# A four-layer graph network on one core: layer 2 takes 33 times 128 targets from strips with two gathered groups inside each, and layer 1's first strips are read ahead of layer 0's node stage

## The chip, the cores and the metric

The kernel runs on one core of one Trainium2 chip. The metric is the device time of one execution in microseconds. The kernel before takes 4623.02 us (median of three runs, 4621.28 to 4625.6).

## The reference

Four graph layers work on 6250 nodes with 64 features and 206250 directed edges, which are sorted by their target (`dst`). Each layer sums messages over the edges of a target and then updates every node with a residual and a layer norm:

```python
x = _layernorm(x + _L0_gnn_ref(x, ..., src, dst))                      # products of source and target features
x = _layernorm(x + _L1_gnn_ref(x, edge_index, ...))                    # msg = h[src] * norm, norm from degrees
x = _layernorm(x + _L2_gnn_ref(x, edge_index, edge_weight, ...))       # msg = dis[row] * ew * dis[col] * h[row]
x = _layernorm(x + _L3_gnn_ref(x, edge_index, edge_attr_32, ...))      # an MLP of every edge, then a sum
```

Layer 2 is the one in which each edge has a weight of its own: `out = segment_sum(norm * h[row], col)`, with `norm = dis[row] * ew * dis[col]`.

## The kernel before, in words

**Two ways to sum over edges.** The edges are padded to 206848 and cut into `NG` = 202 groups of 1024 in the order of their targets. A **gathered** group fetches the 1024 source rows from DRAM with eight indirect DMAs of 128 rows, all issued by GpSimd (POOL, `gather`, L672 to L676), and TensorE (PE) then adds them to a window of 38 targets by eight f32 matmuls with a one-hot matrix (`scatter`, L835 to L840). A **strip** is a dense matrix of all sources (49 blocks of 128) against a range of targets. It is built from slots: for each pair of targets a column of 128 slots holds the edges. VectorE (DVE) turns slot indices into one-hot matrices, PE multiplies them into PSUM, ScalarE (ACT) copies the result to SBUF, and PE then multiplies the node table by the strip.

**The order of the stages.** After a prelude (lists, degrees, slots) each layer has an edge stage and a node stage. Layer 0 builds 25 strips of 256 targets, uses each at once and writes it to DRAM (`adj`, 3136 KB each). Layer 1 has no weights, so it reads the same strips back, two at a time (a chunk, `chunks`, L425), and sums them (`sum_chunks`, L886); there are 12 chunks of two strips and one of a single strip, in two buffers of `strips`. The reads are issued by SyncE (SP) in `read_strips` (L534) once every batch of layer 0's node stage is stored and staged (L564). Layer 2 mixes the two ways. Layer 3 gathers all groups.

**Layer 2's edge stage.** The first `QUARTERS` = 29 times 128 targets come from weighted strips, the rest from gathered groups: group `G0` = 114 to the end, `NGATH` = 88 groups, of which edges that strips already hold get weight zero (L1419). A strip has eight units, numbered 0 to 7. For a unit DVE makes one mask, one one-hot and three products of the mask with the three bf16 parts of the weights (`mark_unit`, L1374 to L1387), PE makes it with 24 matmuls (`make_unit`, L909), and ACT copies it (L1112). Between the units PE also sums the strip before, one seventh of the 49 blocks after each unit but the first (`sum_quarter`, L921), and scatters one gathered group after units 1, 4 and 7 (`GROUPS_AFTER`, L130): three groups in each strip, 87 in the 29 strips, and one more behind the last strip (`REST`). DVE marks the next group's weights and adds the previous group's window at the same places (L1434 to L1440). All of it is in program order on each engine, with two buffers for units, strips and groups. Three strips are peeled, and the others run two in one turn of a loop (`quarters`, L454). A group's indices are loaded by SP when the group two before it has been scattered (L574, L575); POOL then issues its eight gathers (L688 to L692).

**What else stands on SP's queue around the change.** At the end of layer 0's edge stage SP issues the last strip's write, then the load of `XT` (the node features transposed, in the first quarter, and a little of the second, of the memory that `strips` uses, L560), then one table store for each of the ten node batches (L604, L605), each waited for before the next (L622), and only then layer 1's reads. ACT starts the node stage when the edge pass is done and `XT` is in (L1173 to L1175).

Of the kernel before, what the change touches and what calls it, by code (L numbers as in the profile page):

```python
# [105 lines left out]
def gnn_program(nc, x_nodes, x_t, src_cols, dst_cols, dst_first, w_cols, edge_t, weights, rows, out, n_nodes, n_edges):  # L106
# [21 lines left out]

    QUARTERS = NHS + 4
    GROUPS_AFTER = (1, 4, 7)  # L130
    PER = len(GROUPS_AFTER)
    DCUT = QUARTERS * P
    G0 = (DCUT * n_edges // n_nodes // GE - 4) // 2 * 2
    NGATH = NG - G0
# [9 lines left out]
    with ctx:  # L144
# [98 lines left out]
        with ExitStack() as late:  # L243
# [4 lines left out]
            front = sb_late("front", [P, NP])  # L248
            sb_late("under_lists", [P, late_bytes - NP * 4], mybir.dt.uint8)
            same_edge_i = sb_late("same_edge_i", [P, NG * TG], I32)  # L250
# [8 lines left out]
            with ExitStack() as weighed:  # L259
                def sb_weighed(name, shape, dt=F32):  # L260
                    return weighed.enter_context(nc.sbuf_tensor(name, shape, dt))

                strip_w1 = sb_weighed("strip_w1", [P, NH * P])
                w_parts = sb_weighed("w_parts", [P, 3, WCUT], BF16)
                w_lo = sb_weighed("w_lo", [P, 2, 4, P, 2], BF16)
                w_mark = sb_weighed("w_mark", [P, 4, CW, 2], BF16)
                w_hi = sb_weighed("w_hi", [P, 2, 3, 4, CW, 2], BF16)
# [228 lines left out]
        def _(sp):  # L496
# [36 lines left out]

            def read_strips():  # L534

                for c, b, _, halves in chunks(sp):
                    sp.wait_ge(chunk_summed, c + 1)
                    for h in range(halves):
                        sp.dma_start(strips[:, 2 * b + h, :, :].rearrange("p h d -> p (h d)"),
                                     adj[bass.ds(2 * c + h, 1), :, :].rearrange("o p f -> p (o f)"))\  # L540
                          .then_inc(strip_in[b], COLS)

            for layer in range(4):
# [4 lines left out]
                with sp.If(spread == 0):  # L548
                    if layer == 0:
# [10 lines left out]
                        sp.dma_start(XT[:, :], x_t).then_inc(xt_in, COLS)  # L560
                    if layer == 1:
                        for s in range(3):
                            sp.wait_ge(strip_out[s], (NHS // 3 + (s == 0) + 1) * COLS)
                        sp.wait_ge(staged[0], NBATCH)  # L564
                        read_strips()
                        sp.wait_ge(chunk_summed, CHUNKS + 3)
# [205 lines left out]
        def _(pe):  # L772
# [48 lines left out]

            pe.wait_ge(ld_w, 2 * COLS)
            mm(pair[0][0:D + 1, 0:D], wt("w2t_b2"), wt("w3b"), start=True, stop=True).then_inc(w23_mm, 1)

            pe.wait_ge(prepared, SPAN)
            pe.wait_ge(slots_kept, NHS // EB + 2)
            for k in range(2):
# [21 lines left out]
            for layer in range(4):  # L849
                with pe.If(spread == 0):  # L850
# [35 lines left out]
                    def sum_chunks():  # L886

                        for c, b, loaded, halves in chunks(pe):
# [4 lines left out]
                            for h in range(NH):  # L893
                                of_h = strips[:, 2 * b:2 * b + halves, h, :]
                                mm(sum_hm[b][:, 0:n].rearrange("p (k d) -> p k d", k=halves), xparts[:, h, 0:2 * D], of_h,  # L895
# [162 lines left out]
        def _(act):  # L1058
# [19 lines left out]
            for k in range(NHS // EB):  # L1078
                act.wait_ge(slots_turned, k + 1)
                for a in range(2):  # L1080
                    last = nc.scalar.activation(slot_t[:, (a * NHS + k * EB) * P:(a * NHS + (k + 1) * EB) * P], slot_banks[k % 2][a], copy)
                if 4 * k < WSTRIPS:
                    n = min(4 * P, WCUT - 4 * k * P)
                    to = slot_w[:, 4 * k * P:4 * k * P + n] if k < 3 else slot_w_rest[:, 0:n]
                    last = nc.scalar.activation(to, weight_banks[k % 2][:, 0:n], copy)
                last.then_inc(slots_kept, 1)
# [626 lines left out]
```

## Time and profile before

| | us |
|---|---|
| median of three runs | 4623.02 |
| lowest and highest | 4621.28, 4625.6 |
| the profiled execution's own time | 4624.19 |
| its span in the profile | 4622.4 |
| TensorE busy in it | 3105.5 (67%) |
| GpSimd busy | 2554.7 (55%) |
| VectorE busy | 2028.9 (44%) |
| ScalarE busy | 1209.0 (26%) |

The profiled execution lies 1.2 us above the median. Shares of busy time are averages over stages with different limits, so the stages are read one by one: layer 0's strips run to about 847 us, its node stage to about 975, layer 1's strips to 1261, its node stage to 1364, layer 2's edge stage to 2363, its node stage to about 2455, and layer 3 fills the rest.

### The profile page before, as it was taken

To read this page: it belongs to the slowest core of one execution; us is meant where nothing else is said; L and a number is where in the kernel's file an instruction comes from. 1 tells how busy PE (TensorE), PEld (TensorE's weight loads), DVE (VectorE), ACT (ScalarE), POOL (GpSimd) and SP (SyncE) were. 2 spreads that over 40 slices of the span, in tenths; PEclk is the share of its full clock that TensorE was granted. 3 is DMA by queue.
4 is the path that set the end of the run, shared out by engine and by line. 5 is a ranking of instruction groups with operands and counts; after the bars stand their busy time and mean duration, and the time that the engine had idled before them with its cause. 6 is when DMAs were issued, how large, how long until landed. Compare 5 with 4: busy or idle time off the path is not lost.

```text
span 4622.4 us, 84807 instructions
## 1 busy us (share of the span) xinstructions
PE 3105.5 (67%) x30072; PEld 2559.0 (55%) x30072; DVE 2028.9 (44%) x3694; ACT 1209.0 (26%) x1410; POOL 2554.7 (55%) x2548
## 2 busy tenths in 40 slices
PE   2348888769927788887875656656666666666666
PEld 1337777634527777777764444444444444444446
DVE  6988888420177767667752111111111111111115
ACT  0016666200011112111222222222222222222222
POOL 5100000230037777777757777777777777777771
PEclk6559999669958889888865555555555555555555
DMA  2114333247501111111122111111111111111120
GB/s 99 46 25 176 152 148 162 76 179 313 243 17 25 25 24 24 25 24 24 25 39 53 40 40 41 41 41 40 40 41 41 41 40 40 41 41 41 40 38 14
DMA packets 215861, 303.81 MB, mean 66 GB/s; under 512 B 139572, under 2 KB 168710, under 8 KB 209094
## 3 DMA queue, kind: packets, MB, share of 16 engines
q1 hardware_dynamic: 139048, 219.03, 13.3%
q0 software_dynamic: 76640, 82.73, 9.3%
q8 instruction: 78, 1.28, 0.1%
q14 instruction: 95, 0.78, 0.1%
HBM read 203.63 MB, written 97.94 MB: 65 GB/s over the span
## 4 chain that ended last, share of the span: by engine, by line
POOL 45%; issue 28%; PE 17%; DVE 6%; DMA 2%; POOLq 1%; ACT 0%; DVEq 0%; SPq 0%; ACTq 0%
POOL msg L674 42%; PE psum L872 3%; PE psum L895 3%; PE psum L897 3%; PE psum L859 3%; PE psum L857 3%; DVE oh_lo L1227 2%; DVE oh_hi L1347 1%; POOL ell_bf L657 1%; POOL c L711 1%; PE psum L924 1%; PE psum L1041 0%; DMA msg<-table,idx 0%; DMA front<-in_x_t 0%; DMA strips<-adj 0%
## 5 line engine op out<-in xcount | busy, mean ns | idle before, releaser
L674 POOL DMA_INDIRECT msg<-table,idx x2320 | 2294.9, 989 | 749.2 <-issue 738.4
L839 PE MATMUL psum<-onehot,act_in 128*64 128x38 f32 x3232 | 382.6, 304 | 469.9 <-ACT act_in L1127 469.9
L711 POOL TENSOR_TENSOR c<-c,minus_half 128x5 f32<-128x5 f32 (+1 forms) x70 | 89.2, 1288 | 1092.9 <-DVE c L1550 586.1
L839 PEld LDWEIGHTS psum<-onehot,act_in 128*64 128x64 f32 x3232 | 353.1, 220 | 500.7 <-ACT act_in L1127 500.7
L1464 DVE TENSOR_TENSOR act_in<-psum,msg 128x512 f32<-128x512 f32 x202 | 139.7, 692 | 1087.3 <-DMA msg<-table,idx 1087.3
L960 PE MATMUL psum<-ident,onehot 128*38 128x128 bf16 x1616 | 204.5, 307 | 338.6 <-DVE onehot L1459 338.6
L845 PE MATMUL psum<-Wt,edge_sb 128*128 128x256 f32 x808 | 419.3, 674 | 0.0
L1124 ACT ACTIVATE onehot_t<-psum 38x1024 bf16<-38x1024 bf16 x202 | 205.4, 1017 | 809.8 <-PE psum L960 809.8
L1102 ACT ACTIVATE strips_out<-psum 128x784 bf16<-128x784 f32 x400 | 325.8, 823 | 217.7 <-PE psum L872 216.2
L917 PE MATMUL psum<-w_hi,w_lo 128*128 128x98 bf16 x5568 | 330.7, 221 | 45.8 <-DVE w_hi L1385 30.9
L960 PEld LDWEIGHTS psum<-ident,onehot 128*38 128x38 bf16 x1616 | 157.5, 142 | 362.3 <-issue 362.3
L1385 DVE TENSOR_TENSOR w_hi<-w_mark,w_parts 128x784 bf16<-128x784 bf16 x696 | 351.9, 558 | 6.2 <-issue 6.2
L917 PEld LDWEIGHTS psum<-w_hi,w_lo 128*128 128x128 bf16 x5568 | 296.8, 105 | 72.9 <-issue 68.6
L972 PEld LDWEIGHTS psum<-q_win,onehot_t 38*128 38x128 bf16 x4848 | 245.9, 121 | 131.4 <-issue 131.4
L1330 DVE TENSOR_TENSOR accT<-accT,psum 64x38 f32 x290 | 53.3, 184 | 572.9 <-PE psum L839 572.6
L1127 ACT ACTIVATE act_in<-act_in 128x512 f32<-128x512 f32 x202 | 127.1, 629 | 655.5 <-DVE act_in L1464 655.5
L872 PE MATMUL psum<-oh_hi,oh_lo 128*128 128x98 bf16 x3200 | 219.5, 214 | 113.2 <-DVE oh_hi L1347 113.2
L857 PE MATMUL psum<-strips_out,xparts 128*128 128x256 bf16 x1225 | 289.8, 275 | 0.0
L859 PE MATMUL psum<-strips_out,xparts 128*128 128x256 bf16 x1225 | 289.8, 275 | 0.0
L845 PEld LDWEIGHTS psum<-Wt,edge_sb 128*128 128x128 f32 x808 | 237.3, 324 | 75.2 <-issue 38.7
L972 PE MATMUL psum<-q_win,onehot_t 38*128 38x64 bf16 x4848 | 276.1, 230 | 0.0
L1346 DVE TENSOR_TENSOR oh_lo<-iota_t,slot_t 128x2048 bf16<-128x2048 bf16 x200 | 243.9, 1219 | 55.2 <-issue 30.8
(211 smaller groups left out, 4817.8 us busy)
## 6 DMA issues: line engine op xcount, KB each, us to landing
adj<-strips_out SPq DMA_DIRECT2D x25, 3136.0 KB, 9.5
strips<-adj SPq DMA_DIRECT2D x25, 3136.0 KB, 16.8
msg<-table,idx POOLq DMA_INDIRECT x2320
edge_sb<-in_edge_t SPq DMA_DIRECT2D x202, 128.0 KB, 2.1
table<-tab SPq DMA_DIRECT2D x30, 160.0 KB, 2.0
idx<-in_src_cols SPq DMA_DIRECT2D x290, 4.0 KB
q_win<-q_parts_dram SPq DMA_DIRECT2D x202, 14.2 KB
q_parts_dram<-xparts SPq DMA_DIRECT2D x10, 240.0 KB, 2.4
```

What stands on the lines that cost most here:

```text
L674: pool.indirect_dma_start(out=buf[:, t, 0:D], out_offset=None, in_=rows_of, in_offset=bass.IndirectOffsetOnAxis(ap=at[:, t:t + 1], axis=0))\
L839: last = mm(to[b][0:m, :], src[:, t, 0:m], onehot[:, b, t, :], start=t == 0, stop=t == TG - 1)
L845: last = mm(zed[b][:, 4 * h:4 * h + 4, :].rearrange("p t d -> p (t d)"), edge_sb[:, b, h, :], wt("edge", P), start=h == 0, stop=stop, skip ...
L857: mm(strip_hm[b], xparts[:, h, 0:2 * D], of_h, start=h == 0, stop=h == NH - 1, skip_group_check=True)
L859: last = mm(strip_l[b], part_rows[:, (3 * h + 2) * D:(3 * h + 4) * D], of_h, start=h == 0, stop=h == NH - 1, skip_group_check=True)
L872: last = mm(to, oh_lo[:, k // 2 % 2, at // 2, :, at % 2], oh_hi[:, k // 2 % 2, at // 2, :, at % 2], start=t % 4 == 0, stop=t % 4 == 3, ski ...
L917: last = mm(to, w_lo[:, k % 2, t // 2, :, t % 2], w_hi[:, k % 2, p, t // 2, :, t % 2], start=t % 4 == 0 and p == 0, stop=t % 4 == 3 and p ...
L960: last = nc.tensor.transpose(oh_t[b][:, t * P:(t + 1) * P], onehot16[:, b, t, :], ident16[:, :])
L972: last = mm(zed[b][:, t, :], onehot_t[:, b, t * P:(t + 1) * P], q_win[:, b, p * D:(p + 1) * D], start=False, stop=p == 2, skip_group_check ...
L1102: nc.scalar.activation(strips_out[:, s, :, 16 * k:16 * (k + 1)].rearrange("p h (o d) -> p h o d", o=2), made_banks[k % 2][:, :, 0:4 * CW]. ...
L1346: tt(oh_lo[:, q % 2, :, :, :], iota_two(P), across(slot_t, at, P), ALU.is_equal)
L1385: last = tt(w_hi[:, of, p, :, :, :], w_mark[:, :, :, :], across(w_parts[:, p, :], u, CW, 8), ALU.mult)
```

## The change

The number of strips of layer 2 goes from 29 to 33, and the gathered groups inside each from three (after units 1, 4, 7) to two (after units 1 and 5). `G0` becomes 132, so `NGATH` falls from 88 to 70, and `REST`, the groups behind the last strip, goes from 1 to 4. The loop over pairs of strips makes 15 turns instead of 13. `WCUT` grows from 1856 to 2112 slot columns and `WSTRIPS` from 15 to 17, so that ACT's fourth copy is wider and there is a fifth; PE's wait for those copies goes ahead of the small product `w23`. `w_mark` moves to other memory.

For layer 1, the two buffers of `strips` change places, so that chunk 0 goes to the half that `XT` does not use. Its read is issued in layer 0's part of SP's queue, when the edge pass is done and all strips are written, ahead of the table stores. The other chunks are read where all were read before.

```diff
--- before.py
+++ after.py
@@ -126,11 +126,11 @@
 
 
 
-    QUARTERS = NHS + 4
-    GROUPS_AFTER = (1, 4, 7)
+    QUARTERS = NHS + 8
+    GROUPS_AFTER = (1, 5)
     PER = len(GROUPS_AFTER)
     DCUT = QUARTERS * P
-    G0 = (DCUT * n_edges // n_nodes // GE - 4) // 2 * 2
+    G0 = (DCUT * n_edges // n_nodes // GE - 3) // 2 * 2
     NGATH = NG - G0
     REST = NGATH - PER * QUARTERS
     WCUT = QUARTERS * (P // SUB)
@@ -246,7 +246,8 @@
 
             late_bytes = 2 * NHS * P * 2 + 2 * OH * TB * 2
             front = sb_late("front", [P, NP])
-            sb_late("under_lists", [P, late_bytes - NP * 4], mybir.dt.uint8)
+            w_mark = sb_late("w_mark", [P, 4, CW, 2], BF16)
+            sb_late("under_lists", [P, late_bytes - NP * 4 - 4 * CW * 4], mybir.dt.uint8)
             same_edge_i = sb_late("same_edge_i", [P, NG * TG], I32)
             sb_late("same_dst_rel", [P, NG * TG])
             same_src = sb_late("same_src", [P, 2 * NG * TG], BF16)
@@ -263,7 +264,6 @@
                 strip_w1 = sb_weighed("strip_w1", [P, NH * P])
                 w_parts = sb_weighed("w_parts", [P, 3, WCUT], BF16)
                 w_lo = sb_weighed("w_lo", [P, 2, 4, P, 2], BF16)
-                w_mark = sb_weighed("w_mark", [P, 4, CW, 2], BF16)
                 w_hi = sb_weighed("w_hi", [P, 2, 3, 4, CW, 2], BF16)
             act_in = sb_late("act_in", [P, 2, TG, D])
             edge_sb = sb_late("edge_sb", [P, 2, 2, P])
@@ -531,14 +531,21 @@
             sp.wait_ge(flag_ready, 1)
             spread = sp.value_load(flag_i[0:1, 0:1], min_val=0, max_val=1)
 
-            def read_strips():
-
-                for c, b, _, halves in chunks(sp):
-                    sp.wait_ge(chunk_summed, c + 1)
-                    for h in range(halves):
-                        sp.dma_start(strips[:, 2 * b + h, :, :].rearrange("p h d -> p (h d)"),
-                                     adj[bass.ds(2 * c + h, 1), :, :].rearrange("o p f -> p (o f)"))\
-                          .then_inc(strip_in[b], COLS)
+            def read_chunk(c, b, halves=2):
+
+                sp.wait_ge(chunk_summed, c + 1)
+                for h in range(halves):
+                    sp.dma_start(strips[:, 2 * (1 - b) + h, :, :].rearrange("p h d -> p (h d)"),
+                                 adj[bass.ds(2 * c + h, 1), :, :].rearrange("o p f -> p (o f)"))\
+                      .then_inc(strip_in[b], COLS)
+
+            def read_other_chunks():
+
+                with sp.Fori(0, CHUNKS // 2 - 1) as i:
+                    for n in range(2):
+                        read_chunk(2 * i + 1 + n, (1 + n) % 2)
+                read_chunk(CHUNKS - 1, 1)
+                read_chunk(CHUNKS, 0, 1)
 
             for layer in range(4):
                 if layer == 3:
@@ -558,11 +565,13 @@
                                          strips_out[:, s, :, :].rearrange("p h d -> p (h d)")).then_inc(strip_out[s], COLS)
                         sp.wait_ge(unit_made, NHS * UNITS + 4)
                         sp.dma_start(XT[:, :], x_t).then_inc(xt_in, COLS)
-                    if layer == 1:
+                        sp.wait_ge(pass_done, 1)
                         for s in range(3):
                             sp.wait_ge(strip_out[s], (NHS // 3 + (s == 0) + 1) * COLS)
+                        read_chunk(0, 0)
+                    if layer == 1:
                         sp.wait_ge(staged[0], NBATCH)
-                        read_strips()
+                        read_other_chunks()
                         sp.wait_ge(chunk_summed, CHUNKS + 3)
                         sp.dma_start(late_w, slot_w_dram).then_inc(lists_in, COLS)
                         sp.dma_start(dst_rel[:, :], rel_dram).then_inc(lists_in, COLS)
@@ -820,10 +829,10 @@
             mm(hist, zero16[:, :], zero16[:, 0:NB], start=False, stop=True).then_inc(hist_mm, 1)
 
             pe.wait_ge(ld_w, 2 * COLS)
+            pe.wait_ge(slots_kept, NHS // EB + 2)
             mm(pair[0][0:D + 1, 0:D], wt("w2t_b2"), wt("w3b"), start=True, stop=True).then_inc(w23_mm, 1)
 
             pe.wait_ge(prepared, SPAN)
-            pe.wait_ge(slots_kept, NHS // EB + 2)
             for k in range(2):
                 nc.tensor.transpose(pair[1][0:1, k * P:(k + 1) * P], span[:, 3 + k:4 + k], ident[:, :])\
                     .then_inc(span_turned, 1)
@@ -891,7 +900,7 @@
                             pe.nop(nofuse=True)
                             n = halves * HS
                             for h in range(NH):
-                                of_h = strips[:, 2 * b:2 * b + halves, h, :]
+                                of_h = strips[:, 2 * (1 - b):2 * (1 - b) + halves, h, :]
                                 mm(sum_hm[b][:, 0:n].rearrange("p (k d) -> p k d", k=halves), xparts[:, h, 0:2 * D], of_h,
                                    start=h == 0, stop=h == NH - 1, skip_group_check=True)
                                 last = mm(sum_l[b][:, 0:n].rearrange("p (k d) -> p k d", k=halves),
@@ -1081,7 +1090,7 @@
                     last = nc.scalar.activation(slot_t[:, (a * NHS + k * EB) * P:(a * NHS + (k + 1) * EB) * P], slot_banks[k % 2][a], copy)
                 if 4 * k < WSTRIPS:
                     n = min(4 * P, WCUT - 4 * k * P)
-                    to = slot_w[:, 4 * k * P:4 * k * P + n] if k < 3 else slot_w_rest[:, 0:n]
+                    to = slot_w[:, 4 * k * P:4 * k * P + n] if k < 3 else slot_w_rest[:, 4 * (k - 3) * P:4 * (k - 3) * P + n]
                     last = nc.scalar.activation(to, weight_banks[k % 2][:, 0:n], copy)
                 last.then_inc(slots_kept, 1)
             act.wait_ge(w23_mm, 1)
```

## Rows read from the trace of the kernel before

**Rows 1.** The page: the chain that ended last, share of the span by line

```profile
POOL msg L674 42%; PE psum L872 3%; PE psum L895 3%; PE psum L897 3%; PE psum L859 3%; PE psum L857 3%; DVE oh_lo L1227 2%; DVE oh_hi L1347 1%; POOL ell_bf L657 1%; POOL c L711 1%; PE psum L924 1%; PE psum L1041 0%; DMA msg<-table,idx 0%; D
```

**Rows 2.** Busy time of each engine by stretch: layer 1's strips, layer 2's edge stage

```profile
992.00:1262.00 270.00, 267.60 (x1274) 125.25 (x1274) 25.82 (x39) 0.25 (x1) 0.00 (x0) 0.99 0.66 273
...
1376.00:2365.00 989.00, 795.49 (x9825) 737.49 (x9825) 690.69 (x1448) 192.45 (x234) 758.95 (x701) 0.87 0.13 24
```

**Rows 3.** Groups by line, 1380 to 2360 us: xcount | busy, mean ns | idle before

```profile
L674 POOL DMA_INDIRECT msg<-table,idx x699 | 756.4, 1082 | 222.7 <-issue 220.2 <-DMA idx<-in_src_cols 2.4
```

**Rows 4.** Waits, 1700 to 2300 us: total us, times, longest

```profile
PE psum L839 <- DMA msg<-table,idx: 93.1, 33, 7.9
```

**Rows 5.** Timeline of PE in layer 2: start, us, instruction, xcount

```profile
1734.68 1.07 PE L839 MATMUL psum<-onehot,msg 128*64 128x38 f32 x16
...
1735.69 1.27 PE L917 MATMUL psum<-w_hi,w_lo 128*128 128x98 bf16 x24
...
1736.89 1.74 PE L924 MATMUL psum<-strip_w,xparts 128*64 128x128 f32 x14
...
1738.57 1.29 PE L917 MATMUL psum<-w_hi,w_lo 128*128 128x98 bf16 x24
```

**Rows 6.** Timeline of DVE in layer 2, between two waits for PE

```profile
1402.83 0.18 DVE L1330 TENSOR_TENSOR accT<-accT,psum 64x38 f32 x1
...
1403.81 0.56 DVE L1380 TENSOR_TENSOR w_mark<-iota_t,same_src 128x784 bf16<-128x784 bf16 x1
...
1406.51 0.57 DVE L1380 TENSOR_TENSOR w_mark<-iota_t,same_src 128x784 bf16<-128x784 bf16 x1
```

**Rows 7.** Timeline at a turn of layer 2's loop

```profile
1740.40 0.47 DVE L1395 TENSOR_TENSOR onehot<-onehot,weight_cols 128x304 f32<-128x304 f32 x1
...
1743.86 0.57 DVE L1380 TENSOR_TENSOR w_mark<-iota_t,same_src 128x784 bf16<-128x784 bf16 x1 [2.99 <-issue]
...
1749.89 2.12 PE L917 MATMUL psum<-w_hi,w_lo 128*128 128x98 bf16 x24 [1.45 <-DVE w_hi L1385]
```

**Rows 8.** Timeline of POOL: a call beside a busy DVE, one beside an idle

```profile
1406.57 1.32 POOL L674 DMA_INDIRECT msg<-table,idx  x1 [0.30 <-issue]
...
2328.57 0.95 POOL L674 DMA_INDIRECT msg<-table,idx  x1 [0.30 <-issue]
```

**Rows 9.** The chain in order of time: a group's landing, an index load

```profile
1719.32 2.46 DMA msg<-table,idx
...
1745.48 2.43 DMA idx<-in_src_cols
```

**Rows 10.** Timeline ahead of layer 2's first unit

```profile
1364.84 1.12 DVE L1417 CAST w_parts<-strip_w 128x1856 bf16<-128x1856 f32 x1
...
1376.83 2.12 PE L917 MATMUL psum<-w_hi,w_lo 128*128 128x98 bf16 x24 [13.73 <-issue]
```

**Rows 11.** Timeline behind layer 2's last unit

```profile
2347.48 1.74 PE L924 MATMUL psum<-strip_w,xparts 128*64 128x128 f32 x14
...
2350.61 10.89 PE L924 MATMUL psum<-front,xparts 128*64 128x128 f32 x98
...
2361.54 0.28 DVE L1411 TENSOR_TENSOR accT<-accT,psum 64x128 f32<-64x128 f32 x1 [10.44 <-PE psum L924]
...
2362.80 0.18 DVE L1330 TENSOR_TENSOR accT<-accT,psum 64x38 f32 x1 [0.98 <-PE psum L839]
```

**Rows 12.** Timeline at the start of layer 1

```profile
974.46 64.39 SPq L539 DMA_DIRECT2D strips<-adj  x8
...
974.66 0.79 POOL L745 TENSOR_TENSOR xparts<-q_rest,xparts 128x320 bf16<-128x320 f32 x1
...
992.43 0.58 PE L895 MATMUL psum<-strips,xparts 128*128 128x512 bf16 x1 [19.66 <-DMA strips<-adj]
```

**Rows 13.** Timeline of layer 0's node stage

```profile
854.85 0.74 ACT L1140 ACTIVATE x_tb<-front 64x640 f32<-64x640 f32 x1 [19.05 <-DMA front<-in_x_t]
...
883.23 2.75 SPq L605 DMA_DIRECT2D table<-tab  x2
```

## The prediction

> **What bounds the kernel now.** I first read the page's chain of waits [rows 1]. Its largest share is the gather call of POOL, L674, and nothing else comes near. Most of that is layer 3, which the change leaves alone. So I read the two stages that it does touch by themselves [rows 2]. Layer 1's strips take 270 us in which PE is busy for 267.6 at a granted clock of 0.99: PE is the bound there, and only its start can be moved. Layer 2's edge stage takes 989 us, and there no engine is above 81%. The groups by line tell why [rows 3]: 699 gather calls are busy for 756.4 us, and the idle time before them, 222.7 us, is 0.3 us at each call that has no releaser but "issue". The two make 979 of the 980 us of that window, so POOL works through its calls without a gap. The waits say the same from PE's side: in 600 us it waited 93.1 us for gathered rows [rows 4]. A strip of 24 calls therefore lasts 24 x (1.08 + 0.32) = 33.6 us, and 29 strips, from the first make at 1376.8 [rows 10] to the end of the last sum at 2349.2 [rows 11], take 972.4 us, 33.5 each.
>
> **What a strip costs with two groups.** The next engines decide, so each is priced for a strip.
>
> POOL: 16 calls. A call lasts 0.95 us beside an idle DVE and up to 1.32 beside a busy one, with 0.3 between calls [rows 8], and the mean is 1.08 [rows 3]. DVE is at 70% in this stage [rows 2] and will be nearly full, so I take a cost of 1.45 us a call, between the mean's 1.4 and the worst 1.62: 23.2 us a strip, and 25.9 at the worst. The Trainium skill (GPSIMD Engine Reference, the table on its SBUF interfaces) says that GpSimd's interfaces contend with DVE instructions that have two SBUF inputs; the rows agree, since such instructions stood beside the slow calls. By that rule every call would be at the worst price, 25.9 us a strip.
>
> PE: at full clock a make of 24 matmuls takes 1.20 us, a seventh of the sum 1.68, a scatter 1.01 [rows 5]. A strip has eight makes, seven parts of a sum and two scatters: 9.6 + 11.8 + 2.0 = 23.4 us.
>
> DVE: one unit follows the next after 2.70 us, and a group between two units costs 0.98 [rows 6]. With 0.3 for adding the strip before [rows 11], a strip costs 8 x 2.70 + 2 x 0.98 + 0.3 = 23.9 us. To this comes the loop: at a turn DVE stands still for 2.99 us for no reason but "issue" [rows 7]. This was hidden while POOL was late, and now it is on the path. A turn holds two strips, so it is 1.5 us a strip: 25.4 us.
>
> So DVE becomes the bound, with PE and POOL close behind. The Trainium skill (Runtime: NRT & Kernel Launch, section "Instruction fetch mechanics") says that streaming instructions is mostly hidden and that a taken branch whose target isn't at hand costs a fetch; the stall at the turn agrees with the second half. By the first half alone, which would hide the turns, a strip would cost 23.9 us and the sum below would be some 50 us smaller.
>
> What three engines so close lose to each other is not in the trace. From below it is nothing, because two units are buffered. From above I take what is seen behind a turn: PE had idled twice, and a make then took 2.12 us in place of 1.29 [rows 5, 7], as at 1.2 GHz in place of 2.4; the stage's mean clock of 0.87 [rows 2] holds such stretches. If two makes and two parts of a sum are slowed like that, PE lags by 2 x 0.8 + 2 x 1.2 = 4 us at each turn, 2 us a strip. PE has 25.4 - 23.4 = 2.0 us a strip to catch up, so most of this is absorbed, but PE's catching up comes late and DVE waits meanwhile. I take 0.5 us a strip. **A strip takes 25.9 us**, between 25.4 and 27.4.
>
> **The sum for layer 2.** 33 strips x 25.9 = 855 us. The first group is not there before some 8 us after the first make, as now, which now counts: +3. So the loop takes 858 us in place of 972.4: **-114**.
>
> The end grows. Now PE sums the last strip (10.89 us) and one group follows, so that DVE's last add ends at 2363.0, 13.8 us behind the loop [rows 11]. Afterwards four groups follow. The third of them can only be gathered when the first has been scattered, which PE does behind the last strip's sum: 1.0 us for the last copy, 10.9 for the sum, 1.0 for the scatter, 2.4 + 0.4 for the indices [rows 9], which is 15.7 us behind the loop. Then come 16 calls at 1.25 us, with DVE idle [rows 8] (20.0), less the last call's own share, which lies in the landing's 2.5 us [rows 9] (-1.2 + 2.5), and 1.9 for the scatter at low clock and the add. That is 39 us, **+25**. Between +18, if the gathers of the third start earlier, and +30.
>
> The head: DVE's passes over the slot weights have 2112 columns in place of 1856, 14% more of at most the 12.0 us from the first such pass to the first make [rows 10]: at most +1.7; I take **+1**. The loads of the larger arrays are issued at the end of layer 1's strips, 100 us ahead, and stay hidden behind that layer's node stage. Moving `w_mark` costs nothing, as its shape is the same. Two more transposes and 256 more copied columns in the prelude lie beside DVE's marking at L1227, which is what the chain goes through there [rows 1]; without that cover they would cost below 1 us. PE's wait for the copies is moved ahead of one small matmul and nothing waits for that: 0.
>
> **The early read.** At present SP issues chunk 0 at 974.46, POOL's last split of the table ends at 975.45, and PE starts at 992.43, when the strips are in [rows 12]. With the chunk already there, PE starts at about 975.6: **-17**. Chunk 1 is still read at 974.5 and lands after the same 17.5 us, at 992, while PE needs at least 270/12.5 = 21.6 us for chunk 0 [rows 2], so it stays hidden; each later chunk is again read within one chunk's time. The gain comes once.
>
> What the moved step passes on SP's queue: two waits (the edge pass, the strips' writes) and two DMAs of 3136 KB now stand ahead of ten table stores. Both waits are for work that ACT's first node copy at 854.85 needs in part, or that was written with it. Even if the read started only then, it would end at 872.4, and the first store is issued at 883.2 [rows 13], so the stores are not late. The read does share the DMA engines with the end of the load of `XT`, for which ACT waits until 854.85 [rows 13]: between 0 and +6; I take +1, since `XT` is queued first. Layer 1: **-16**.
>
> **Together:** -114 + 25 + 1 - 16 = -104 us. The sum is made against the profiled execution's own 4624.2, which gives 4520; the median of the runs is 1.2 lower, so I predict **4519 us**, 2.2% less. About 0.2% (9 us) is what a measurement of this kernel can tell from no change.
>
> **The rivals.**
>
> *DVE alone sets the pace.* If the buffers absorb everything, a strip takes 25.4 us and the first group's 3 us vanish: -134 + 25 + 1 - 16 = -124, 4499 us. For it: PE's and POOL's spare time of 2 us a strip. Against: the spare time of PE is used up behind each turn. Chance 0.16.
>
> *POOL remains the bound.* If every call is at the worst price, 1.62 us, and each group adds 0.5 us for its turnaround, a strip takes 26.9 us, so 888 + 3, and the end adds 4: -81 + 29 + 1 - 16 = -67, 4556 us. For it: in that busy stretch calls are slow. Against: elsewhere in the stage the mean is 1.08, with DVE at 70%. The skill's rule on the shared interfaces speaks for it. Chance 0.12.
>
> *The early read gives nothing.* If it delays `XT` by 6 us and PE is not released earlier for another reason, as a chunk 1 that comes late, layer 1 gains nothing: 4535 us. This is also the case in which that part does not do what it says. Chance 0.10.
>
> *Slower: PE's clock.* PE no longer waits long for gathers, but short and often for DVE. If its clock stays at the lower level for most of the stage, a strip costs PE up to 2 x 23.4 = 46.8 us. It decides from the point where 33 strips last as long as now: (972.4 - 25 - 1 + 16) / 33 = 29.2 us, a mean clock of 23.4 / 29.2 = 0.80 with PE never idle. At 0.75 a strip takes 31.2 us, 1030 in all: +57 + 25 + 1 - 16 = +67, 4690 us. Against: it was 0.87 with waits of up to 7.9 us [rows 2, 4]. The Trainium skill (TensorE: Matmul & The Clock Gate, "Part 1: The HAM clock gate") says that the slow state is the default and that only sustained activity lifts it; by that rule more even work raises the clock, but waits for DVE at each strip could keep it down. Chance 0.03.
>
> **How the numbers follow.** The forecast has 0.59, so 4519 is the time. Its own bounds, strips of 25.4 to 26.6 us and the end's +18 to +30, give 4495 to 4548. To hold 8 in 10 the range takes in most of the first rival and the third, and stops just short of POOL's: 4490 to 4552. Faster by over 0.2%: all but the last case and a little for what I don't see, 0.95; within 0.2%: 0.02; slower: 0.03.
>
> **What the changed profile would show.** Layer 2's edge stage of about 898 us in place of 986 between its first make and its last add, with DVE above 85% busy, PE's clock at or above 0.87, POOL with waits for index loads, and the stall of 3 us at each of 15 turns in the chain. Between the last unit and the last add 39 us. Layer 1's first matmul within 1 us of the last split, and waits of POOL's L674 gone from the chain of layer 2. I would be wrong if POOL's calls still follow each other without a gap through the stage, if the mean strip is outside 25.4 to 27.4 us, or if PE's first matmul of layer 1 still waits for a DMA.

## The result, and the profile after

Each kernel was timed in turn with the kernel before on the same chip. The changed kernel takes **4454.9 us** (median of 4 runs, 4452.7 to 4456.0) where the kernel before takes 4622.9, a ratio of 0.9635 with a 95% interval of 0.9623 to 0.9647: 3.6% less. Forecast were 4519 us and a range from 4490 to 4552, so the sign is right and the size is not: the change brings 168 us where 104 were worked out. The profiled execution's span is 4453.1 us.

The page of the changed kernel, from its parts on the queues and on the chain (cf. [rows 1]):

```profile
q14 instruction: 36, 0.29, 0.0%
...
POOL msg L683 30%; PE psum L1050 1%; PE psum L1043 0%; PE psum L1031 0%; POOL c L720 0%; POOLq L450 0%; ACT x_tb L1171 0%; PE psum L1027 0%; PE psum L1028 0%; PE psum L1059 0%; DMA msg<-table,idx 0%; POOLq L700 0%; ACT s_t L1150 0%; DMA q_p
```

The gather call, L683 here, falls from 42% of the chain to 30%: what is left of it is layer 3. The row of q14 is a queue that carries instructions to an engine (packets, MB, share of the DMA engines' time); it is used further down.

The same stretches as in [rows 2], by the windows of the changed kernel. The columns are stretch, its length, then PE, PEld, DVE, ACT and POOL busy with their counts, granted clock, DMA share and GB/s:

```profile
1360.00:1846.00 486.00, 466.57 (x6437) 433.51 (x6438) 465.05 (x956) 133.45 (x162) 370.74 (x331) 0.98 0.13 23
1846.00:2149.00 303.00, 295.60 (x4091) 274.64 (x4088) 287.79 (x591) 84.03 (x102) 226.69 (x204) 1.00 0.12 22
```

Here PE is busy for 96% and 98% of the stretches, DVE for 96% and 95%, and the clock is 0.98 and 1.00, its upper level of 2.4 GHz almost throughout, where it was 0.87. POOL's busy share, 75%, misleads again, and the groups by line show why (1362 to 2150 us: count, busy, mean ns, idle before; cf. [rows 3]):

```profile
L683 POOL DMA_INDIRECT msg<-table,idx x534 | 597.1, 1118 | 191.6 <-issue 164.1 <-DMA idx<-in_src_cols 27.5
L926 PE MATMUL psum<-w_hi,w_lo 128*128 128x98 bf16 x6328 | 340.7, 209 | 23.7 <-DVE w_hi L1394 23.7
```

597.1 + 164.1 = 761 of 788 us are calls and the 0.3 us behind each, so POOL's true slack is the 27.5 us in which it waited for index loads, that is for a free buffer. A call costs 1.12 + 0.31 = 1.43 us, beside the 1.45 that were taken, with DVE now almost full. PE waits for DVE's `w_hi` for 23.7 us. The waits of DVE in the same stretch (total us, times, longest) are these two rows, and no row says "issue":

```profile
DVE accT L1420 <- PE psum L933: 3.9, 1, 3.9
DVE w_mark L1389 <- PE psum L926: 2.8, 4, 1.7
```

So DVE is the bound: it waits for 6.7 of 788 us in all, and at no turn of the loop (the 2.8 us lie before 1500 us, the 3.9 behind the loop's end). The timeline of DVE across one marking, a group and the next marking (start, us; cf. [rows 6]):

```profile
1886.28 0.57 DVE L1389 TENSOR_TENSOR w_mark<-iota_t,same_src 128x784 bf16<-128x784 bf16 x1
...
1889.88 0.56 DVE L1389 TENSOR_TENSOR w_mark<-iota_t,same_src 128x784 bf16<-128x784 bf16 x1
...
1892.61 0.57 DVE L1389 TENSOR_TENSOR w_mark<-iota_t,same_src 128x784 bf16<-128x784 bf16 x1
```

A unit without a group takes 2.73 us and one with a group 3.60; the prediction took 2.70 and 3.68 from [rows 6].

The start of layer 1, by the timeline (cf. [rows 12]):

```profile
974.57 0.95 SPq L538 DMA_DIRECT2D strips<-adj  x2
974.89 0.79 POOL L754 TENSOR_TENSOR xparts<-q_rest,xparts 128x320 bf16<-128x320 f32 x1
...
976.13 0.59 PE L904 MATMUL psum<-strips,xparts 128*128 128x512 bf16 x1 [3.15 <-POOL xparts L754]
```

PE's first matmul now waits for POOL's last split and no longer for the strips; it comes at 976.1 in place of 992.4. And the end of layer 2 (cf. [rows 11]):

```profile
2148.03 1.74 PE L933 MATMUL psum<-strip_w,xparts 128*64 128x128 f32 x14
...
2163.99 0.94 POOL L683 DMA_INDIRECT msg<-table,idx  x1 [7.61 <-DMA idx<-in_src_cols]
...
2189.70 0.18 DVE L1339 TENSOR_TENSOR accT<-accT,psum 64x38 f32 x1 [12.35 <-PE psum L848]
```

The third group's first call waits until 2163.99, 14.2 us behind the loop, for the buffer that the first group frees.

Where the 169.3 us between the two spans went, each from rows like these:

| part | before, us | after, us | measured | predicted |
|---|---|---|---|---|
| start of layer 1 (first matmul) | 992.4 | 976.1 | -16.3 | -16 |
| head of layer 2 (first make) | 1376.8 | 1361.2 | +0.7 | +1 |
| loop of layer 2, first make to end of last unit's sum | 972.4 | 788.6 | -183.8 | -114 |
| end of layer 2, from there to the last add | 13.8 | 40.1 | +26.3 | +25 |
| node stage of layer 2 and layer 3 | | | +3.8 | 0 |

The head's row holds what is left once layer 1's earlier start is taken off. The last row is within what layer 3 varies by from trace to trace (see below). All of the miss lies in one row: a strip takes 788.6 / 33 = 23.9 us and not 25.9. That is the prediction's price of DVE's own instructions, 23.9, with nothing for the turn of the loop and nothing for coupling.

### The profile page after: what moved, and what is told of

It is laid out like the page before. It is cut to its first block, busy times and chain, and to the rows that moved or that the text cites. A ratio compares the mean times of both kernels' runs of the same rounds, so it can differ in the third digit from the quotient of the medians.

```text
span 4453.1 us, 86589 instructions
## 1 busy us (share of the span) xinstructions
PE 3093.6 (69%) x30946; PEld 2551.6 (57%) x30946; DVE 2093.0 (47%) x3804; ACT 1235.6 (28%) x1443; POOL 2416.0 (54%) x2404
## 4 chain that ended last, share of the span: by engine, by line
POOL 30%; issue 18%; PE 2%; POOLq 0%; ACT 0%; DMA 0%; DVE 0%; ACTq 0%; SPq 0%; DVEq 0%
POOL msg L683 30%; PE psum L1050 1%; PE psum L1043 0%; PE psum L1031 0%; POOL c L720 0%; POOLq L450 0%; ACT x_tb L1171 0%; PE psum L1027 0%; PE psum L1028 0%; PE psum L1059 0%; DMA msg<-table,idx 0%; POOLq L700 0%; ACT s_t L1150 0%; DMA q_parts_dram<-xparts 0%; POOLq L144 0%
## 5 line engine op out<-in xcount | busy, mean ns | idle before, releaser
L683 POOL DMA_INDIRECT msg<-table,idx x2176 | 2156.0, 991 | 731.4 <-issue 689.6
L1394 DVE TENSOR_TENSOR w_hi<-w_mark,w_parts 128x784 bf16<-128x784 bf16 x792 | 398.5, 556 | 0.0
L926 PE MATMUL psum<-w_hi,w_lo 128*128 128x98 bf16 x6336 | 341.3, 209 | 38.1 <-DVE w_hi L1394 23.7
L881 PE MATMUL psum<-oh_hi,oh_lo 128*128 128x98 bf16 x3200 | 219.5, 214 | 113.1 <-DVE oh_hi L1356 113.1
## 6 DMA issues: line engine op xcount, KB each, us to landing
strips<-adj SPq DMA_DIRECT2D x25, 3136.0 KB, 14.2
q_win<-q_parts_dram SPq DMA_DIRECT2D x202, 14.2 KB
```

The lines of the kernel that those rows point to most:

```text
L683: pool.indirect_dma_start(out=buf[:, t, 0:D], out_offset=None, in_=rows_of, in_offset=bass.IndirectOffsetOnAxis(ap=at[:, t:t + 1], axis=0))\
L881: last = mm(to, oh_lo[:, k // 2 % 2, at // 2, :, at % 2], oh_hi[:, k // 2 % 2, at // 2, :, at % 2], start=t % 4 == 0, stop=t % 4 == 3, ski ...
L926: last = mm(to, w_lo[:, k % 2, t // 2, :, t % 2], w_hi[:, k % 2, p, t // 2, :, t % 2], start=t % 4 == 0 and p == 0, stop=t % 4 == 3 and p ...
L1394: last = tt(w_hi[:, of, p, :, :, :], w_mark[:, :, :, :], across(w_parts[:, p, :], u, CW, 8), ALU.mult)
```

## Experiments

The sum had 1.5 us a strip for the turn of the loop, taken from the stall of 2.99 us in [rows 7]. After the change that stall is gone. The question is why, since the loop still turns once in two strips. One difference is that DVE's loop body has become shorter: counted in program order, 292 instructions before and 268 after. Two theories stood at first. By the one, the body's length decides: the instructions of a longer body must be fetched again at each turn. The rival is that the stall before came from something else that the change removed, such as PE or POOL being late. Later, the place at which the body lies was set against its length. The packets on the instruction queue are a witness beside the time: the page of before counts 95 on q14, the page after 36. By stretch it is plainer. In one turn of layer 2's loop before (1900 to 1968 us) the DMA view has

```profile
q14 instruction: 5, 0.04, 0.2%
```

and in the changed kernel it has no row of q14 at all from 1480 to 2140 us. (Of the page's 36 packets, 17 lie in layer 0's strips, 400 to 840 us, where before has 17 too.)

Two cautions go with the differences below. The median of the kernel before moved between 4622.9 and 4626.4 us from session to session. And layer 3, which no kernel changes, takes 2164.6 to 2173.0 us in the traces, from its first gather to the end. So a difference of less than some 5 us between two kernels says nothing by itself.

### The two parts by themselves

The changed kernel with chunk 0 read at its old place:

```diff
-                        sp.wait_ge(pass_done, 1)
+                    if layer == 1:
                         for s in range(3):
                             sp.wait_ge(strip_out[s], (NHS // 3 + (s == 0) + 1) * COLS)
+                        sp.wait_ge(staged[0], NBATCH)
                         read_chunk(0, 0)
-                    if layer == 1:
-                        sp.wait_ge(staged[0], NBATCH)
                         read_other_chunks()
```

> The changed kernel with chunk 0 of layer 1 read where it was read before. Theory (the early read is worth what PE starts earlier, 992.4 against 976.1 us): 4455 + 16 = 4471 us, with PE's first matmul of layer 1 again released by a DMA. Rival (the read hides but costs something elsewhere, in the node stage): a difference below 12 us.

Measured: 4473.2 us (4471.6 to 4474.7), ratio 0.9668 (0.9652 to 0.9685), 18.3 us above the changed kernel. By its trace PE's first matmul of layer 1 is at 989.84, 13.7 us later than in the changed kernel, behind 19.14 us for the strips. The other 4.6 us lie in the loop of layer 2 (3.6 us more) and in what varies between sessions.

The kernel before with the early read alone (the diff's part on `read_chunk` and PE's index into `strips`, nothing else):

> The kernel before with the early read alone. Theory: 4623 - 16 = 4607 us. Rival (it was part of the unexpected gain): below 4595 us.

Measured: 4606.9 us, ratio 0.9957 (0.9940 to 0.9973), 18.5 us below its kernel before (4625.4). Its first matmul of layer 1 is at 976.8, 15.6 us earlier than before. Both agree: the early read is worth 14 to 16 us at the start of layer 1, 18 us in the whole times with their spread, and adds to the other part.

### The length of DVE's loop body

In each of these three kernels waits on values long passed are put into DVE's loop, 12, 6 or 9 times two. They change nothing but the number of instructions (the page counts 360 more for the first, 24 in each of 15 turns); here the first, for a body of 292 as before:

```diff
+                                if not peeled and k == 3:
+                                    for _ in range(12):
+                                        dve.wait_ge(consts, 9)
+                                        dve.wait_ge(cleared, 6)
```

> The changed kernel with waits on long-passed values added to DVE's loop of layer 2, so that its body has 292 instructions, as many as before, in place of 268. Theory A (the stall at a turn comes from fetching the body anew, and the changed body no longer needs that): the stall of some 3 us comes back at each of the 15 turns, with some 100 packets on the second instruction queue in place of 36, and the time is 4455 + 45 to 61 = 4500 to 4516 us. Theory B (the stall belonged to something else of the old loop, such as the group after its last unit): only what the 24 waits cost, 0 to 20 us, and no stall.

Measured: 4502.7 us (4500.6 to 4506.4), ratio 0.9732 (0.9716 to 0.9748), 47.8 us above the changed kernel. The loop from the first to the last make takes 833.3 us in place of 786.7, 46.6 us more, which is 3.1 us for each of 15 turns. The loop jumps back only 14 times in 15 turns, and the timeline has 14 such stalls with 2.6 to 2.8 us of waiting, so one jump costs 3.3 us. DVE's timeline at one of them, with PE's make that ends there, and the queue's row on its page:

```profile
1579.27 1.51 DVE L1394 TENSOR_TENSOR w_hi<-w_mark,w_parts 128x784 bf16<-128x784 bf16 x3
1581.91 1.28 PE L926 MATMUL psum<-w_hi,w_lo 128*128 128x98 bf16 x24
1583.35 0.57 DVE L1389 TENSOR_TENSOR w_mark<-iota_t,same_src 128x784 bf16<-128x784 bf16 x1 [2.57 <-PE psum L926]
```

```profile
q14 instruction: 105, 0.86, 0.1%
```

The stall is back at the same instruction, and q14 has 105 packets in place of 36: 63 of them from 1480 to 2140 us, five for each turn, where the changed kernel has none. Here the trace names PE as the releaser, and [rows 7] named "issue". By this row alone the stall could be PE's doing: its make ended just before. So the next kernels have to settle it.

With 6 in place of 12, a body of 280:

> The same with half as many added waits, a body of 280 instructions. Theory A: either no stall (time within 10 us of 4455) or the whole one (4500 to 4516), depending on which side of the limit 280 lies, with the packets of the instruction queue going with it. Theory B, or a price for each added wait: half of what the body of 292 adds.

Measured: 4455.4 us, ratio 0.9631 (0.9615 to 0.9647), 36 packets: as the changed kernel. So the added waits themselves cost nothing that can be seen. With 9, a body of 286:

> The changed kernel with a body of 286 instructions, between 280 (no stall) and 292 (3.1 us at each turn). Either theory: all or nothing, 4455 or 4503 us; a value between would speak for a price that grows with the body.

Measured: 4459.9 us (4458.2 to 4462.2), ratio 0.9638 (0.9621 to 0.9654), 35 packets; its makes take 787.5 us. The 5 us above the changed kernel lie in layer 3, 5.2 us longer in this trace. Between 286 and 292 instructions the whole of the stall appears at once. A cost of the waits, or a PE that is late, would grow gradually.

A turn of the loop every six strips and not every two (five turns, a body of 800 instructions):

```diff
-                        for q, b, _, c in quarters(dve):
+                        for q, b, _, c in quarters_by_six(dve):
```

> The changed kernel with DVE's loop of layer 2 running six strips in one turn (a body of 800 instructions, five turns) in place of two (268, fifteen turns); not one instruction more is carried out within the strips. Theory A (a body that is too long is fetched anew at each turn): a stall at each of five turns, at least the 3.1 us of the body of 292 and at most the 9.9 of layer 0's loop, so 4455 + 15 to 50 = 4470 to 4505 us. Theory B (a turn costs something whatever the body): ten turns fewer, so 4455 or less.

Measured: 4466.9 us, ratio 0.9657 (0.9641 to 0.9674), 12 us above the changed kernel. The makes take 793.0 us, 6.3 more than in the changed kernel. The timeline has a stall of 1.5 to 1.6 us at each of the four jumps back, and the page counts 71 packets, eight for each turn of this loop. The sign is that of the fetch: five turns of a long body cost more than fifteen of a short one. The size is less than was expected. Most of the rest of the 12 us lies in layer 3, 5.4 us longer in this trace.

### The place at which the body lies

If it were only the length, the same body of 292 would stall wherever it lies. The next kernel has it, and 64 instructions more early in DVE's program, so that both loops lie 64 instructions further on (4096 bytes, if one takes 64). They are waits again; here two of them share one instruction, and the page counts 64 more:

```diff
             dve.wait_ge(ld_src, COLS)
+            for _ in range(64):
+                dve.wait_ge(consts, 9)
+                dve.wait_ge(ld_src, COLS)
```

> The kernel with the body of 292 instructions, and 64 more instructions (waits on passed values) early in DVE's program, so that both of DVE's long loops start 64 instructions later; the instruction queue of the runs fetches 8192 bytes at a time, which is 128 instructions of 64 bytes. Theory L (the length of the body alone decides): the stalls of layer 2 stay, 4503 us. Theory P (what decides is how the body lies against these blocks): with another place the body of 292 needs one block less and the stalls of layer 2 go, and layer 0's loop, which has 284 instructions and is moved too, loses DVE's stall of 9.9 us, worth some 14 us as the run with two strips in a turn showed: 4440 us.

Measured: 4444.6 us (4441.6 to 4445.6), ratio 0.9611 (0.9595 to 0.9627): 58 us less than with the same body and no shift, and 10 us less than the changed kernel itself. The makes take 789.8 us; in all the traces without the stall they take 786.6 to 790.3. The queue's row on its page, and then the timeline of DVE in layer 0, at the place where the changed kernel had stood still:

```profile
q14 instruction: 21, 0.17, 0.0%
```

```profile
460.76 1.23 DVE L1358 TENSOR_TENSOR oh_lo<-iota_t,slot_t 128x2048 bf16<-128x2048 bf16 x1 [0.31 <-issue]
```

The changed kernel at that place, and its waits from 340 to 850 us:

```profile
467.75 1.22 DVE L1355 TENSOR_TENSOR oh_lo<-iota_t,slot_t 128x2048 bf16<-128x2048 bf16 x1 [9.85 <-issue]
```

```profile
DVE oh_lo L1355 <- issue: 29.6, 3, 9.9
```

So layer 0's loop had a stall of the same kind, three times 9.9 us for its three jumps back. The kernel before has the same row (29.6 us, 3 times), and the shift removes it too. The DMA view has no row of q14 from 430 to 840 us here. The changed kernel, with its body of 268, and the same shift:

> The changed kernel (body of 268) moved by the same 64 instructions. Theory L: nothing moves, 4455 us and DVE's stall of 9.9 us in layer 0 stays. Theory P: no stall in layer 2, as without the shift, and layer 0's stall of DVE goes, some 14 us: 4441 us, and the same time as the moved body of 292.

Measured: 4444.9 us (4439.2 to 4447.2), ratio 0.9615 (0.9599 to 0.9631), 21 packets. Length 268 or 292 no longer matters. Length alone is refuted, and so is PE as the cause of the stall, since the same work at another address has none.

What the place has to be was still open between two readings. The queue's packets are 0.86 MB / 105 = 8192 bytes, 128 instructions if one takes 64 bytes. Either a body must touch at most three such blocks, or at most two pages of 16384 bytes. Counted in program order from one unknown start, 49 to 54 instructions ahead of DVE's own program, both fit all the runs so far. A shift by 128 instructions tells them apart, since it moves the body by a whole block and by half a page (`range(128)` in place of `range(64)` above, body of 292):

> The body of layer 2's loop on DVE has 292 instructions again, and 128 waits on values long passed stand early in DVE's program in place of 64, so that every later instruction lies 8192 bytes behind its place in the run x3_pad_292, which stalled. Two readings of where a loop has to lie fit all the runs so far. Reading one: instructions are held in blocks of 8192 bytes and a body must touch at most three of them. A shift by 8192 bytes then changes nothing: layer 2's stalls of about 3.1 us a turn are back (loop of 833 us), so is the 9.9 us stall of DVE in layer 0, over 100 packets on the instruction queue, and 4503 + 5 = 4507 us. Reading two: they are held in pages of 16384 bytes and a body must touch at most two. Counted from the program's order with one unknown start (49 to 54 instructions, from the runs with 286 and 292), layer 2's body then lies at 94 of 256 and ends at 386, below 512, and layer 0's at 115 and ends at 399: neither stalls, a loop of 787 to 790 us, some 20 packets, and 4445 + 2 = 4447 us.

Measured: 4512.5 us (4511.5 to 4513.5), ratio 0.9759 (0.9743 to 0.9776). The makes take 836.0 us. Its page and, in layer 0, its timeline:

```profile
q14 instruction: 106, 0.87, 0.1%
```

```profile
476.54 1.22 DVE L1358 TENSOR_TENSOR oh_lo<-iota_t,slot_t 128x2048 bf16<-128x2048 bf16 x1 [9.87 <-issue]
```

Both stalls are back, with 63 packets on q14 from 1490 to 2150 us: the first reading holds, and the second falls. The time is 5 us above the expected 4507. That lies ahead of both loops: the first matmul of L800, in the prelude, starts at 39.0 us and not at 30.1 as in the changed kernel, and layer 0's first make at 336.2 and not at 327.2. With 64 instructions it was 2.3 us; why 128 cost 9 isn't shown.

### The end of layer 2, layer 0's loop, and both

This kernel gathers two groups fewer in all (68), so that two stand behind the last strip where there were four:

```diff
-    G0 = (DCUT * n_edges // n_nodes // GE - 3) // 2 * 2
+    G0 = (DCUT * n_edges // n_nodes // GE - 2) // 2 * 2
```

> The changed kernel with G0 = 134 in place of 132, so that 68 groups are gathered and two, not four, follow the last strip. Theory (the end behind the last unit is two groups' gathers of 12.5 us each, after the wait for the indices): the end shrinks from 40 to some 15 us, 4455 - 25 = 4430 us. Rival (the end hides beside the node stage's start, or is replaced by another wait): less than 12 us are gained.

Measured: 4431.3 us, ratio 0.9578 (0.9562 to 0.9594), 23.6 us less than the changed kernel. Its last add of layer 2:

```profile
2151.84 1.74 PE L933 MATMUL psum<-strip_w,xparts 128*64 128x128 f32 x14
...
2166.56 0.18 DVE L1339 TENSOR_TENSOR accT<-accT,psum 64x38 f32 x1 [1.05 <-PE psum L848]
```

It ends 13.2 us behind the last unit's sum, as before the change (13.8), and not 40.1.

DVE's loop of layer 0 by two strips a turn (a body of 96 instructions and eleven turns, in place of 284 and four):

```diff
-                        with dve.Fori(0, NHS // 6) as i:
-                            for n in range(1, 7):
+                        for q in range(UNITS // 2):
+                            mark(UNITS // 2 + q, q)
+                        with dve.Fori(0, (NHS - 1) // 2 - 1) as i:
+                            for n in range(2, 4):
...
```

> The changed kernel with DVE's loop of layer 0 running two strips in one turn (a body of 96 instructions, eleven turns) in place of six (284, four turns). Theory A: the stalls of 9.9 us at three turns of layer 0's loop are of the same kind and vanish, up to 4455 - 30 to 40 = 4415 to 4425 us. Rival: PE's own loop there has 1508 instructions and keeps a stall of its own at the same three turns, so that less than 15 us are gained.

Measured: 4447.3 us, ratio 0.9614 (0.9598 to 0.9630), 7.6 us less than the changed kernel, as the rival said. Layer 2 starts 13.5 us earlier (first make at 1347.7); the page counts 19 packets. Only about half of DVE's 29.6 us was on the path, as PE has stalls of its own in that layer (L881 waits for "issue" for 27.4 us there). And layer 3 was 3.4 us longer in this trace, which hides part of the gain.

Both together are the fastest kernel here:

> The last two edits together. If both gains hold and lie in different stages, they add up: 4455 - 25 - (what the layer 0 edit gives alone, 0 to 40) = 4390 to 4430 us.

Measured: 4416.2 us (4413.1 to 4418.7), ratio 0.9548 (0.9532 to 0.9564): 209 us below its kernel before (4625.3), 39 below the changed kernel.

## Why the prediction was wrong, point by point

**The step that failed** is the turn of the loop: "This was hidden while POOL was late, and now it is on the path. A turn holds two strips, so it is 1.5 us a strip". The stall was real, and when put back (`x3_pad_292`) it costs 46.6 us in all, beside the 50 of the sum (which took half of 2.99 us for all 33 strips, though the loop jumps back 14 times: 42 us). What failed is that it was carried over from the trace of before as a property of the loop. It is a property of how long the body is and where it lies. After the change the loop's packets on q14 and its stalls are gone (no row in 660 us, where before has five packets a turn). By the block rule that the runs left standing, 292 instructions touched four blocks before; after, 268 from another start touch three, with room for 18 to 23 more. The change made the body 24 instructions shorter, and moved its start 24 nearer to the head of DVE's program, only in passing; by the rule it took both, as 268 from the old start would still touch four. The Trainium skill (Runtime: NRT & Kernel Launch, section "Instruction fetch mechanics") says that a taken branch whose target isn't in the pages at hand must fetch it first. The traces agree: the queue's packets fall and rise with the stall. Its pages are of 16 KiB and two are at hand; here the packets of q14 are of 8192 bytes, and a rule of two pages of 16 KiB would have spared `x14_shift128_292` its stall, which it had. The skill's other sentence, that streaming is mostly hidden, gave a strip of 23.9 us in the prediction, which is what came, but for another reason: nothing was streamed in that loop.

**The coupling of 0.5 us a strip** (16 us) and the first group's 3 us did not appear either. The coupling was taken from what follows a turn's stall, in [rows 7], so it fell with the stall. Even with the stall put back a strip takes 835.1 / 33 = 25.3 us, from the first make to the end of the last unit's sum, no more than DVE's work and the stall together (23.9 + 46.6 / 33), so the two buffered units absorb it all. 50 + 16 + 3 = 69 us, which is the miss of 183.8 - 114 = 70. The prediction's own sign of being wrong, a mean strip outside 25.4 to 27.4 us, came true with 23.9.

**What held.** DVE's price, 23.9 us a strip, to the tenth. POOL's call, 1.43 us beside 1.45. PE as close behind: busy 762 of 789 us in the two windows, 23.1 us a strip beside 23.4. The end: +26.3 beside +25, for the reason given, the third group's gather starting 14.2 us behind the loop beside 15.7; `x6_last_groups` shows it by taking the end away. The head, +0.7 beside +1. The early read, -16.3 beside -16, shown by `x1_late_read` and `x2_early_only`. The cost of +1 for `XT` was right too: its load took 18.9 us from issue to ACT's first copy, beside 18.3 before and 17.9 in `x1_late_read`. PE's clock was feared in a rival and rose instead, from 0.87 to 0.98 and 1.00: PE no longer has long waits.

**The rivals.** None was right as it stood. "DVE alone sets the pace" came nearest and still kept the turns: 4499. Without them its own terms give 33 x 23.9 = 789, -184 + 25 + 1 - 16 = -174, 4449 us, 6 below what was measured. The prediction named that case as a page's rule, "some 50 us smaller", and gave it no chance: the range rested on a stall that every term shared. That is the error in the range.

## What to carry to other kernels

A stall at a loop's turn that only "issue" explains belongs to the program's layout: any change of the instruction count, in the loop or ahead of it, can remove it or bring one, so it is priced both ways, with and without, and its removal tried by itself. Count the packets of the instruction queue, for the whole page and for the loop's own stretch: five a turn against none told it at once, while the changed kernel's 36 still held layer 0's stalls. And where a change turns the bound from one engine to the next, its end deserves the same look as its loop: here two groups behind the last strip cost 24 us.

## What the runs showed of the hardware

- A DVE loop of 292 instructions costs 3.3 us at each jump back or nothing, by where it lies (`x3_pad_292`, `x12_shift_292`). It is all or nothing: 286 nothing, 292 all of it. A shift by 64 instructions takes it away, one by 128 does not. This fits a rule that a body stays at hand if it touches at most three blocks of 8192 bytes, with one start, 49 to 54 instructions ahead of DVE's own program, for all the kernels here and for both loops. Where a body touches four blocks by that rule, each turn moves five packets, in both loops. The block addresses themselves are in no trace, so that rule is inferred, and so is that one instruction takes 64 bytes of them.
- The same miss is dearer in layer 0, 9.9 us, where SP moves whole strips. In the changed kernel DVE is idle from 457.9 to 467.75 us. From 457 to 462 the strip's write keeps the DMA engines at a share of 94.7% and q14 moves nothing; its two packets come between 462 and 467. That the fetch waits behind the write fits this, but was not tried by itself.
- With five turns of 800 instructions the miss cost 1.5 to 1.6 us at each of four jumps back. Why it is less than 3.3 is open.
- The releaser that a trace names for such a stall isn't reliable: "issue" in [rows 7], PE's make in `x3_pad_292`, at the same instruction. The kernel before has both: its stall before 1540.14 us is put down to PE (2.76 us), and seven waits there of up to 3.1 us to "issue".
